# A decoder layer on one core: one-pass softmax shift, two normalisations on another engine, routing in batches of groups

**Trace summary.** How to read it: one execution, slowest core, us unless ns; L and a number is a source line. 1 busy time by engine, 2 the same in 40 slices (tenths; PEclk the granted TensorE clock), 3 DMA queues, 4 the chain that set the end, 5 groups by cost and what they waited for, 6 DMA issues and landing times.

```text
span 1230.3 us, 26935 instructions
## 1 busy us (share of the span) xinstructions
PE 1041.4 (85%) x7507; PEld 836.8 (68%) x7507; DVE 800.5 (65%) x2440; ACT 601.3 (49%) x1093; POOL 546.4 (44%) x703
## 2 busy tenths in 40 slices
PE   3369999999999999999989998889129999999990
PEld 2247767677667666676766676666029999999990
DVE  1457777977888878788788887653225455555553
ACT  2124565454555655555555545534116666666650
POOL 4341342634635536446446454230445555545550
PEclk9999999998999999999999989967559999999995
DMA  8300000100100000000000000000032222233329
GB/s 331 148 13 1 13 14 1 31 14 18 31 0 30 23 7 30 17 13 30 4 26 30 0 22 14 9 18 5 20 81 68 66 65 67 66 102 101 98 79 273
DMA packets 70809, 60.92 MB, mean 50 GB/s; under 512 B 9051, under 2 KB 64065, under 8 KB 70496
## 3 DMA queue, kind: packets, MB, share of 16 engines
q1 hardware_dynamic: 52448, 38.49, 10.6%
q0 software_dynamic: 8704, 17.00, 4.3%
q10 hardware_dynamic: 9600, 4.73, 1.3%
HBM read 29.48 MB, written 31.75 MB: 50 GB/s over the span
## 4 chain that ended last, share of the span: by engine, by line
PE 60%; DVE 18%; issue 8%; ACT 6%; POOL 4%; DMA 3%; DVEq 1%; ACTq 0%; SPq 0%; POOLq 0%
PE bank L603 14%; PE S L397 11%; PE PT L408 10%; PE PT L586 9%; PE bank L623 6%; DVE z L1095 3%; PE S L573 3%; DVE mraw L1084 2%; PE bank L629 2%; DVE xn L1075 2%; ACT xn L836 2%; ACT z L842 2%; DVE mclip L1088 2%; PE bank L388 1%; POOL expert_rows L1004 1%
## 5 line engine op out<-in xcount | busy, mean ns | idle before, releaser
L603 PE MATMUL bank<-pT,v 77*64 77x128 f32 x2048 | 263.1, 284 | 0.9 <-DVE ao L1113 0.5
L603 PEld LDWEIGHTS bank<-pT,v 77*64 77x64 f32 x2048 | 215.8, 140 | 46.8 <-issue 33.5
L849 ACT COPY pT<-PT 77x512 f32<-77x512 f32 x256 | 143.4, 582 | 211.6 <-PE PT L586 210.3
L463 POOL DMA_INDIRECT y_rows<-x_hg,xt x144 | 143.8, 999 | 146.8 <-DVE x_hg L422 136.0
L586 PE MATMUL PT<-ident,z 128*77 128x128 f32 x1024 | 162.0, 293 | 23.3 <-ACT z L842 23.2
L1004 POOL DMA_INDIRECT expert_rows<-row,slot x128 | 129.7, 1014 | 117.1 <-DVE slot L1202 76.3
L586 PEld LDWEIGHTS PT<-ident,z 128*77 128x77 f32 x1024 | 118.3, 154 | 78.4 <-ACT z L842 46.4
L397 PE MATMUL S<-xtT,hs_hn 128*128 128x128 f32 x1152 | 157.8, 280 | 0.5 <-DVE xtT L431 0.3
L408 PE MATMUL PT<-xb_xbeta,z 128*128 128x128 f32 x1152 | 152.1, 275 | 0.0
L397 PEld LDWEIGHTS S<-xtT,hs_hn 128*128 128x128 f32 x1152 | 141.1, 193 | 5.6 <-issue 2.1
L408 PEld LDWEIGHTS PT<-xb_xbeta,z 128*128 128x128 f32 x1152 | 140.2, 192 | 0.0
(11 more groups left out here) (172 smaller groups left out, 1557.0 us busy)
## 6 DMA issues: line engine op xcount, KB each, us to landing
xt<-expert_rows SPq DMA_DIRECT2D x144, 65.5 KB, 1.8
y_rows<-zeros SPq DMA_DIRECT2D x16, 512.0 KB, 5.6
xs<-x SPq DMA_DIRECT2D x16, 256.0 KB, 2.8
w_s<-w SPq DMA_DIRECT2D x2, 2048.0 KB, 12.3
qT_cT<-y_rows SPq DMA_DIRECT2D x16, 256.0 KB
w_s<-y_rows SPq DMA_DIRECT2D x16, 256.0 KB, 4.4
out<-w_s ACTq DMA_DIRECT2D x16, 256.0 KB, 4.9
y_rows<-x_hg,xt POOLq DMA_INDIRECT x144, 2.3
```

The costliest lines, as they stand in the source:

```text
L463: pool.indirect_dma_start(out=y_rows[kt], out_offset=bass.IndirectOffsetOnAxis(ap=xt[:, slot, P:P + 1].bitcast(U32), axis=0), in_=ys[:, sl ...
L603: ins = pe.matmul(pv[at, (q // 2) * P:(q // 2 + 1) * P], v2[:, b, h, :], pT[:, b % 2, h * P:(h + 1) * P], start=(j == 0), stop=(j == HG - 1))
L849: act.copy(pT[:, b % 2, c * 512:(c + 1) * 512], PT[c % 2][0:NK, :]).then_inc(pt_freed, 1)
```

**Timings so far.**

| | before |
|---|---|
| median of 3 runs | 1237.78 us |
| the profiled execution | 1232.06 us |
| its span | 1230.3 us |
| PE busy | 1041.4 us (85%) |
| DVE busy | 800.5 us (65%) |
| ACT busy | 601.3 us (49%) |
| POOL busy | 546.4 us (44%) |
| mean granted clock | 0.943 |

**Task.**

```python
x = x + attn(layernorm(x))          # linear attention, 16 heads of 8: q, k = elu(.) + 1
x = x + cross(layernorm(x), ctx)    # softmax attention over 77 context rows, 16 heads
x = x + moe(layernorm(x))           # 8 experts, top 2, capacity per (choice, expert)
...
    attn = jnp.clip(attn, -CLAMP, CLAMP)              # cross: 16 heads x 128 x 77 scores a sequence
    attn = jax.nn.softmax(attn, axis=-1)
...
    logits = x_flat @ router_w.T                      # moe
    top_v, top_i = jax.lax.top_k(softmax(logits), 2)
    for k in range(2):
        pos = cumsum(onehot(top_i[:, k]), axis=0)[...] - 1
        keep = pos < C
        buf[slot(eid, pos)] = x_flat                  # a token goes to the next free row of its expert
        y = gelu(buf @ w1) @ w2
        out += y[slot] * gate * keep
```

**Change tried.**

- Softmax shift: the row maxima of a tile are one reduction over all four quadrants of S in place of two, and the subtraction into z is one instruction in place of four. TensorE's scores of the next tile wait for that one instruction.
- The normalisations into hn and xn2 are four ScalarE instructions each (scale and bias) and no longer VectorE's. GpSimd computes the bias (shift) for them. The M stage normalises at the start of the next iteration.
- The third layernorm is written straight into the rows that are sent (8 groups of rows are kept), so the copy into them goes.
- The logits are computed token-major by four matmuls, and not transposed afterwards. The choice of the experts, the positions (a scan along the tiles) and the slots are computed for four groups at once (BATCHES), for the last four groups one by one. The rows are sent by a table of iterations (SCATTER).
- q's exponential and relu both read PSUM; a clip on VectorE goes.
- w2 shares its memory with pT and is loaded when the last cross attention has been multiplied.
- The loop over the middle iterations is written out, on SyncE too.

```diff
-USES = [("xnT", "L"), ("aoT", "R"), ("xn2T", "M"), ("q", "L"), ("x2", "R"), ("kp0", "L"), ("kp1", "L"),
-        ("pv0", "X"), ("kv0", "L"), ("kv1", "L"), ("pvT0", "X"), ("nd0", "L"), ("nd1", "L"),
-        ("cT", "L"), ("pv1", "X"), ("hs", "L"), ("pvT1", "X"), ("xn3T", "R"), ("pv2", "X"),
-        ("k2T", "M"), ("pvT2", "X"), ("lgT", "R"), ("q2T", "M"), ("pv3", "X"), ("v2", "M"), ("pvT3", "X")]
-LAG = {"N": -1, "L": 0, "M": 1, "X": 2, "R": 3, "W": 4, "V": 5}
+USES = [("xnT", "L"), ("aoT", "R"), ("q", "L"), ("x2", "R"), ("kp0", "L"), ("kp1", "L"),
+        ("pv0", "X"), ("kv0", "L"), ("kv1", "L"), ("xn2T", "M"), ("pvT0", "X"), ("nd0", "L"), ("nd1", "L"),
+        ("cT", "L"), ("pv1", "X"), ("hs", "L"), ("ranks", "C"), ("pvT1", "X"), ("xn3T", "R"), ("pv2", "X"),
+        ("k2T", "M"), ("pvT2", "X"), ("lg", "R"), ("q2T", "M"), ("pv3", "X"), ("v2", "M"), ("pvT3", "X")]
+LAG = {"N": -1, "L": 0, "M": 1, "X": 2, "R": 3, "C": 4}
+LAST = 20
+
+BATCHES = [(0, 4), (4, 8), (8, 12), (12, 13), (13, 14), (14, 15), (15, 16)]
+ENDS = {e - 1: k for k, (s, e) in enumerate(BATCHES)}
+ROWS = 8
+SCATTER = {8: [0], 9: [1], 10: [2], 11: [3], 12: [4], 13: [5], 14: [6], 15: [7], 16: [8, 9], 17: [10, 12],
+           18: [11, 13], 19: [14], 20: [15]}
...
-            for i in range(LAG["V"] + 1):
+            for i in range(LAST + 1):
                 body(i)
-            with eng.Fori(LAG["V"] + 1, NG - 1) as i:
-                body(i)
-            for i in range(NG - 1, NG + LAG["V"]):
...
+            for m in range(ROWS):
+                sp.wait_ge(sent[m], NG // ROWS * T * 2 * 16)
             sp.wait_ge(cleared, CLEARS * 16)
...
-                        pe.wait_ge(z_ready, n * 4 - 3 + q)
+                        pe.wait_ge(z_ready, n)
...
-                    if not (isinstance(gr, int) and gr < 1):
-                        pe.wait_ge(ranks_read, gr)
                     scores(gx, 0, range(2, 4))
                 if R:
+                    m, u = use_of("pvT3", i - 1)
+                    pe.wait_ge(freed[m], u + 1)
                     transpose_tiles("aoT", i, lambda b: ao[:, b, :])
-                if M:
-                    pe.wait_ge(xn2_ready, gm * T + T)
-                    transpose_tiles("xn2T", i, lambda b: xn2[:, b, :])
...
+                if M:
+                    pe.wait_ge(xn2_ready, gm * T + T)
+                    transpose_tiles("xn2T", i, lambda b: xn2[:, b, :])
...
+                if C:
+                    k = ENDS[gc]
+                    w = 2 * E * tiles_of(k)[0]
+                    pe.wait_ge(chosen, (k + 1) * CHOOSE)
+                    dst, done = begin("ranks", i)
+                    pe.matmul(dst[:, 0:w], later[:], hot[:, 0:w], start=True, stop=True)
+                    pe.matmul(dst[:, w:2 * w], ones[:], hot[:, 0:w], start=True, stop=True).then_inc(done, 1)
...
-                    dst, done = begin("lgT", i)
-                    pe.matmul(dst[0:E, :], wr_s[:], xn3T[:], start=True, stop=True).then_inc(done, 1)
+                    each_tile("lg", i, part(xn3T), lambda b: wr_s[:], width=E)
                 if X:
                     weights_T(gx, 3)
-                if R:
-
-                    m, u = use_of("lgT", i)
-                    pe.wait_ge(z_ready, (gx * T + T) * 4 if X else NB * 4)
-                    wait_apart(pe, freed[m], u + 1)
-                    for b in range(T):
-                        ins = pe.transpose(logits[:, b * E:(b + 1) * E], lgT[:, b * P:(b + 1) * P], ident[0:E, 0:E])
-                    ins.then_inc(routed, 1)
...
-            sp.dma_start(w2_s[:], w2).then_inc(ffn_in, 16)
...
-            with sp.Fori(3, NG - 1) as g:
+            for g in range(3, NG - 1):
                 load_x(g + 1)
                 load_ctx(g)
             load_ctx(NG - 1)
+            b, n = use_of("pv3", NG - 1 + LAG["X"])
+            sp.wait_ge(filled[b], n + 1)
+            sp.dma_start(w2_s[:], w2).then_inc(ffn_in, 16)
...
-                    empty(xn2T[:], "xn2T", i)
+                    normal(lambda b: xn2[:, b, :], lambda b: x1[:, b, :], rs2, shift2, rs2_ready, xn2_ready, gm)
                 if L:
                     b, n = use_of("q", i)
                     act.wait_ge(filled[b], n + 1)
-                    act.activation(rq[:], bank[b][:], ACT.Identity, bias=vc[:, V_BQ:V_BQ + 1]).then_inc(freed[b], 1)
-                    act.wait_ge(freed[b], n + 1)
-                    act.activation(eq[:], rq[:], ACT.Exp).then_inc(eq_ready, 1)
+                    act.activation(rq[:], bank[b][:], ACT.Relu, bias=vc[:, V_BQ:V_BQ + 1])
+                    act.activation(eq[:], bank[b][:], ACT.Exp, bias=vc[:, V_BQ:V_BQ + 1]).then_inc(freed[b], 1)
...
-                if W:
-                    if not (isinstance(gw, int) and gw == 0):
-                        act.wait_ge(sent, gw * (T * 2 * 16))
-                    act.copy(row[:, :, 0:P], xn3[:]).then_inc(row_filled, 1)
+                if M:
+                    empty(xn2T[:], "xn2T", i)
...
-                    normal(lambda b: xn3[:, b, :], tile_of(gr), rs3, shift3, rs3_ready, xn3_ready, gr)
+                    at = gr % ROWS * T
+                    if gr >= ROWS:
+                        act.wait_ge(sent[gr % ROWS], gr // ROWS * T * 2 * 16)
+                    normal(lambda b: row[:, at + b, 0:P], tile_of(gr), rs3, shift3, rs3_ready, xn3_ready, gr)
...
+                if L:
+                    normal(lambda b: hn[:, b, :], lambda b: hs[:, b, :], hrs, hshift, hrs_ready, hn_ready, i)
...
+                if R and gr in ENDS:
+                    k = ENDS[gr]
+                    w, _ = tiles_of(k)
+                    if k:
+                        act.wait_ge(gate_steps, k * 3)
+                    act.wait_ge(chosen, (k + 1) * CHOOSE)
+                    act.activation(eg[:, 0:w], gap[:, 0:w], ACT.Exp).then_inc(eg_ready, 1)
...
-                if V:
-                    pool.wait_ge(gate_steps, gv * 3 + 3)
-                    pool.wait_ge(row_filled, gv + 1)
-                    wait_apart(pool, placed, (gv + 1) * PLACE)
+                N, L, M, R, C = (runs(stage, i) for stage in "NLMRC")
+                gm, gr, gc = (i - LAG[stage] for stage in "MRC")
+                for g in SCATTER.get(i, []):
+                    k = max(n for n, (first, _) in enumerate(BATCHES) if first <= g)
+                    pool.wait_ge(gate_steps, k * 3 + 3)
+                    pool.wait_ge(xn3_ready, (g + 1) * T)
+                    wait_apart(pool, placed, (k + 1) * PLACE)
                     for b in range(T):
-                        for k in range(2):
+                        n = (g - BATCHES[k][0]) * T + b
+                        for v in range(2):
                             pool.indirect_dma_start(
-                                out=expert_rows, out_offset=bass.IndirectOffsetOnAxis(
-                                    ap=slot[:, b * 2 + k:b * 2 + k + 1], axis=0),
-                                in_=row[:, b, :], in_offset=None,
-                                bounds_check=EMPTY - 1, oob_is_err=False).then_inc(sent, 16)
+                                out=expert_rows,
+                                out_offset=bass.IndirectOffsetOnAxis(ap=slot[:, k % 4, v, n:n + 1], axis=0),
+                                in_=row[:, g % ROWS * T + b, :], in_offset=None,
+                                bounds_check=EMPTY - 1, oob_is_err=False).then_inc(sent[g % ROWS], 16)
...
-                    inverse_root(hrs, hmv, EPS_ATTN_LN, hmoments, hrs_part, hrs_ready, i)
-                    pool.wait_ge(hn_ready, i * T + T)
-                    pool.tensor_tensor(hg[:], hn[:], bc(vb[:, V_GAMMA], 1, T), ALU.mult).then_inc(hg_ready, 1)
-                    pool.wait_ge(hg_ready, i + 1)
-                    pool.tensor_tensor(x1[:], hg[:], xbeta[:], ALU.add).then_inc(x1_ready, 1)
-                if N:
-                    inverse_root(rs, mv, EPS, moments, rs_part, rs_ready, i + 1, shift)
-                if L:
-                    inverse_root(rs2, mv2, EPS, moments2, rs2_part, rs2_ready, i)
+                    inverse_root(hrs, hmv, EPS_ATTN_LN, hmoments, hrs_part, hrs_ready, i, hshift)
                 if M:
...
+                    pool.wait_ge(hn_ready, i * T + T)
+                    pool.tensor_tensor(hg[:], hn[:], bc(vb[:, V_GAMMA], 1, T), ALU.mult).then_inc(hg_ready, 1)
+                    pool.wait_ge(hg_ready, i + 1)
+                    if i:
+                        pool.wait_ge(xn2_ready, i * T)
+                    pool.tensor_tensor(x1[:], hg[:], xbeta[:], ALU.add).then_inc(x1_ready, 1)
+                if N:
+                    inverse_root(rs, mv, EPS, moments, rs_part, rs_ready, i + 1, shift)
+                if L:
+                    inverse_root(rs2, mv2, EPS, moments2, rs2_part, rs2_ready, i, shift2)
...
             def softmax_shift(g, b):
 
                 n = g * T + b
-                for half in range(2):
-                    qs = slice(2 * half, 2 * half + 2)
-                    dve.wait_ge(scored, n * 2 + half + 1)
```

(196 more changed lines are left out.)

114 lines of the change are left out of this document (46 added, 68 removed).

**Effect.** Change in run time: +7.0%.

The changed kernel takes 1321.59 us (median of 4 runs, 1317.74 to 1324.89), the kernel before 1234.51 us in the same comparison. The ratio is 1.0696 with a 95% interval of 1.0631 to 1.0761: 7% slower, 87 us.

What follows compares the result with a forecast made beforehand. TensorE, busy 44.5 of 48.2 us, was taken to set the pace for most of an iteration, VectorE's chain for some 18 us. A net 3.6 us for each of 16 iterations, 58 us, gave 1180 us, range 1148 to 1215.

Steps and rivals of the forecast that it cites:

- VectorE would lose about 10 us of work in an iteration: Pipelined part: VectorE loses some 10 us of its 39.9 us an iteration and stops being the pace.
- The one-pass shift: Softmax shift on VectorE: four fewer instructions a tile save 0.6 us, 2.4 us a group.
- Batching: Choosing experts and positions on VectorE, batched over groups, should save about 4.5 us.
- the moved normalisations: Two normalisations leave VectorE: 2.07 us on the chain and 4 x 0.34 us.
- TensorE's 3.7 us idle time in an iteration would turn into gain: Pipelined part: this idle time, some stretched busy time and under 1 us of dropped matmuls are on the path; net 3.6 us.
- The chain hn, GpSimd's two passes, moments, xn2: Across ScalarE and GpSimd into the next iteration: may hold TensorE by 1 to 2 us.
- The sentence on the slower outcome: Iterations: that chain, with scores waiting for a whole z, adds 2 us each, giving 1270 us; chance of slower 0.07.
- The drain and the experts' part: After the pipelined iterations: both stay as they are, with no gain or loss.
- w2's late load: Load of w2 in the experts' part: arrives unnoticed, at no cost.

**Why the prediction was wrong.**

The forecast was 1180 us, 58 us faster; the kernel became 87 us slower. The main cause is where the change puts its work in the order of ScalarE and GpSimd. At the boundary of two iterations two short ScalarE instructions that TensorE needs come late, one hand-over behind the other: the 0.35 us copy pvs, behind an xn whose scale GpSimd computes only after two passes over a late hn; and q's exponential, which stands behind the normalisation of xn2. In the changed kernel TensorE waits 31.6 us for the first from 120 to 720 us and 1.2 us for the second; with the first mended it waits 20.9 us for the second. With the xn scale moved ahead of the wait for hn alone the kernel took 1282.7 us, and with xn2 also moved behind q's exponential 1236.0 us, the time of the kernel before (ratio 1.0002, 0.997 to 1.0034).

Point by point:

- That VectorE would lose about 10 us of work in an iteration was near right: it lost 126 us in all (800.5 to 674.8), 7.9 us a group. The one-pass shift saved 0.58 us a tile, as forecast (0.6). Batching, the moved normalisations and the clip of q did the rest; what each of them saved was not measured alone.
- That TensorE's 3.7 us idle time in an iteration would turn into gain, 3.6 us net, is one of the two steps that failed. With the two late hand-overs mended, and VectorE 138 us less busy, the time was only that of the kernel before. A part of this is a third late hand-over, which the two moves leave in place: when the experts of four groups are chosen at once, ScalarE's last instruction of the iteration waits for VectorE's choice, the copy xnT stands behind it, and TensorE waits up to 5.9 us. The three iterations with a choice took 52.3 to 56.1 us, about 16 us more in all than three at 48.2 (an estimate from these times). But the late iterations without one took 46.6 to 49.1 us where they had taken 48.2, so there was no gain there either, and from 120 to 270 us, where no choice falls, TensorE still idled 3.5 of 47.4 us. The chain of waits ran through VectorE for 18 us an iteration, but TensorE was at work beside it, for 15.9 of the 17.0 us from 410.5 to 427.5 us in the kernel before: shortening such a stretch frees only the idle time in it, and the idle time moved to other partners (VectorE's sum that empties x2's bank, hs, and ScalarE's k).
- The chain hn, GpSimd's two passes, moments, xn2 was named as the risk, but priced at 1 to 2 us an iteration. This is the other step that failed, and the one that made the kernel slower: a late iteration took 8.2 us longer, 3.5 us of it TensorE idle and 4.7 us more busy time at a lower clock. It was mis-sized because only the chain itself was summed. What else stands behind it in each engine's order was left out: GpSimd's scale for the next xn, the pvs copy behind xn, and q's exponential behind xn2. The sentence on the slower outcome had the right mechanism, but with 2 us an iteration and 1270 us it also named the wait for a whole z, for which the runs show no part in the loss: with the old softmax shift put back alone the kernel took 1330.5 us, no less than 1321.6.
- The clock was not in the sum at all. The granted clock was 1.00 from 320 to 520 us before, where regular waits were 0.3 to 1.5 us long, and 0.88 after, where the longest of each iteration were 2 to 3 us. But the clock is a part that comes with the gaps, and is not simply added: when 24 constant transposes kept TensorE at full clock over the first gap, the kernel took 1315.4 us, not clearly less than 1321.6, since TensorE only reached the next wait sooner; the stretch behind the gap took 7.1 us at the full clock and 8.0 us at the half.
- The drain and the experts' part took the same together (516.2 for 515.2 us), and TensorE has no wait for w2's late load among its waits, as forecast.

What stays open: the second move was not tried without the first, so how the 86 us would split in the other order is not known. Nor was the change made without its ScalarE part, nor with the third hand-over mended.

**What to carry to other kernels.**

When work moves to an engine with time to spare, list what stands behind it in that engine's order and who waits for each of these; a 0.35 us copy behind a late input can hold the busiest engine in every iteration. Put what the bottleneck waits for ahead of what only has to be done, and where two late hand-overs follow each other, expect the second to appear only when the first is mended. Work taken off an engine that the chain passes through is worth no more than the idle time of the bottleneck beside it.

**What the runs showed of the hardware.**

The clip of z on VectorE, 128x1232 in place, always took 801 to 803 ns in the kernel before. In the changed kernel it took up to 2833 ns. Its timeline there:

```profile
416.57 1.28 POOL L1012 TENSOR_TENSOR xb_xbeta<-xn,vb 128x512 f32<-128x512 f32 x1
416.90 2.83 DVE L1102 TENSOR_SCALAR z<-z 128x1232 f32<-128x1232 f32 x1
...
417.79 1.27 POOL L1013 TENSOR_TENSOR xb_xbeta<-xs,vb 128x512 f32<-128x512 f32 x1
...
420.31 0.63 PE L631 MATMUL bank<-ident,xn 128*128 128x128 f32 x4 [2.12 <-DVE kvm L1250]
```

It begins beside the first of two GpSimd passes and ends 0.67 us after the second, as if it had waited for both; kvm behind it came late, and TensorE idled 2.1 us, with a granted clock of 0.71 from 420 to 424 us. The Trainium skill, "SBUF — State Buffer", section "Who interferes with whom", says that such a VectorE instruction (tensor_scalar with one SBUF input) can take the port pair it shares with GpSimd, and that the loser fully blocks; the 2.83 for 0.80 us agree. With the two orders mended the longest clip was 1622 ns and the wait for kvm fell from 12.9 to 3.6 us (120 to 720 us). No run removed this collision by itself, so its share of the 87 us was not measured.

From 380 to 480 us TensorE had four idle gaps of 2.1 to 2.9 us in the changed kernel. Within 2 us of the end of each the granted clock fell to 0.50, stayed there for 3 to 7 us with TensorE busy for nearly all of them, and was 1.00 again. The kernel before, with regular waits of at most 1.5 us, kept 1.00 from 320 to 720 us. The length of the last gap alone does not decide: at 500, 554 and 670 us the clock fell too, and TensorE's longest gaps in the 12 us ahead were 0.9 and 0.5 us.
